# Quantising split between ScalarE and VectorE, and output weights' parts in two buffers, in an eight-layer gated stack

**Profile.** One profiled execution on the slowest core, in us unless ns is written; L12 is line 12 of the kernel. 1 busy time (PEld: TensorE's weight loads), 2 busy tenths in 40 slices (PEclk: granted clock), 3 DMA queues, 4 the chain that ended last, 5 costly groups with the idle time before them and its releaser, 6 DMA issues. The chain is left out here.

```text
span 1738.7 us, 27579 instructions
## 1 busy us (share of the span) xinstructions
PE 1557.3 (90%) x9560; PEld 930.5 (54%) x9560; DVE 1199.9 (69%) x2221; ACT 1075.7 (62%) x1922; POOL 1014.5 (58%) x702
## 2 busy tenths in 40 slices
PE   2798999999999999689789999999977889999778
PEld 0375666666666653335555555555423767675333
DVE  7446678787877787773566767676654577779664
ACT  1338878777788774331487877777771376657251
POOL 6627758667677664443466776577642266646261
PEclk9899999999999999899999999999998999999888
DMA  3214456465554455500145543554351156556510
GB/s 121 115 62 102 110 128 147 92 152 139 105 143 98 104 126 113 209 0 21 83 109 134 137 122 89 135 136 95 82 125 66 47 127 148 109 109 130 154 80 25
DMA packets 245610, 188.30 MB, mean 108 GB/s; under 512 B 23728, under 2 KB 237104, under 8 KB 238304
## 3 DMA queue, kind: packets, MB, share of 16 engines
q1 hardware_dynamic: 236624, 146.17, 36.0%
q10 hardware_dynamic: 8848, 40.37, 7.2%
HBM read 76.35 MB, written 1.05 MB: 45 GB/s over the span
## 5 line engine op out<-in xcount | busy, mean ns | idle before, releaser
L1035 POOL TENSOR_TENSOR l1x_probs<-l1x_exp,l1x_probs 128x768 bf16<-128x768 f32 x128 | 233.5, 1828 | 101.5 <-ACT l1x_probs L747 101.3
L1035 POOL TENSOR_TENSOR l2x_probs<-l2x_exp,l2x_probs 128x512 bf16<-128x512 f32 x128 | 163.7, 1282 | 128.4 <-ACT l2x_probs L747 128.4
L739 ACT ACTIVATE l1x_exp<-psum,l1x_exp_bias,l1x_q_scale 128x768 f32<-128x768 f32 x128 | 126.6, 989 | 118.7 <-DVE l1x_exp_bias L926 117.5
L31 PE MATMUL psum<-round_weights_hi,context_T_hi 128*128 128x256 bf16 (+1 forms) x640 | 172.2, 269 | 10.8 <-PEq L1577 6.1
L33 PE MATMUL psum<-round_weights_hi,context_T_lo 128*128 128x256 bf16 (+1 forms) x640 | 172.2, 269 | 0.0
L32 PE MATMUL psum<-round_weights_lo,context_T_hi 128*128 128x256 bf16 (+1 forms) x640 | 172.1, 269 | 0.0
L1040 POOL TENSOR_TENSOR round_weights_lo<-round_weights,round_weights_hi 128x1024 bf16<-128x1024 f32 (+1 forms) x60 | 124.3, 2076 | 70.7 <-ACT round_weights_hi L780 70.7
L1035 POOL TENSOR_TENSOR l3x_probs<-l3x_exp,l3x_probs 128x768 bf16<-128x768 f32 x64 | 116.5, 1824 | 75.5 <-ACT l3x_probs L747 75.5
L739 ACT ACTIVATE l2x_exp<-l2x_exp,l2x_exp_bias 128x512 f32<-128x512 f32 x128 | 91.8, 717 | 96.0 <-DVE l2x_exp_bias L918 94.7
L747 ACT ACTIVATE l1x_probs<-l1x_exp 128x768 bf16<-128x768 f32 x128 | 136.7, 1068 | 1.0
L924 DVE TENSOR_REDUCE l1x_score_max<-psum 128x1 f32<-128x768 f32 x128 | 121.8, 952 | 15.1 <-PE psum L33 14.9
(11 more groups left out here) (375 smaller groups left out, 4787.2 us busy)
## 6 DMA issues: line engine op xcount, KB each, us to landing
l1x_pT<-l1x_prob_blocks SPq DMA_DIRECT2D x504, 96.0 KB, 2.3
l2x_pT<-l2x_prob_blocks SPq DMA_DIRECT2D x504, 64.0 KB, 2.0
l3x_pT<-l3x_prob_blocks SPq DMA_DIRECT2D x248, 96.0 KB, 2.3
round_weights<-l_qkv_dram ACTq DMA_DIRECT2D x12, 1536.0 KB, 6.9
l1x_wo_raw<-l_wo_dram ACTq DMA_DIRECT2D x7, 1024.0 KB, 4.7
l2x_wo_raw<-l_wo_dram ACTq DMA_DIRECT2D x7, 1024.0 KB, 5.5
round_weights<-l_qkv_dram SPq DMA_DIRECT2D x4, 1536.0 KB, 10.2
l3f_w_raw<-l_w_dram SPq DMA_DIRECT2D x6, 1024.0 KB, 13.8
```

What stands on the lines that cost most here:

```text
L31: pe.matmul(out, lh, rh, start=first, stop=False)
L739: act.activation(E[:], E[:] if self.rope else c.ps[:, lo:hi], ACT.Exp, bias=self.bias[:, i:i + 1], scale=scale, accum_out=self.sums[:, i:i ...
L1035: pool.tensor_tensor(low, self.E[u % 3][:], high, ALU.subtract).then_inc(self.p_lo, 1)
```

**Starting point.**

| what | value |
|---|---|
| three runs | 1740.25, 1742.48, 1743.17 us |
| median | 1742.48 us |
| profiled execution, its own time | 1740.48 us |
| its span in the trace | 1738.7 us |
| busy, TensorE | 1557.3 us (90%) |
| busy, VectorE | 1199.9 us (69%) |
| busy, ScalarE | 1075.7 us (62%) |
| busy, GpSimd | 1014.5 us (58%) |
| mean granted TensorE clock | 0.96 |

**Reference program.**

```python
def fake_quant(x, scale, zp):
    q = jnp.clip(jnp.round(x / s + z), 0.0, 255.0)
    return (q - z) * s
x = x + tanh(g_xattn[0]) * matmul(fake_quant(layernorm(x)), fake_quant(ctx))   # L0 product
x = x + tanh(g_ffn[0])   * lora_experts(layernorm(x))
x = x + tanh(g_xattn[1]) * attention1(layernorm(x), ctx)    # 8 rounds, normed q and k: l1x
x = x + tanh(g_ffn[1])   * sparse_rows(layernorm(x))
x = x + tanh(g_xattn[2]) * attention2(layernorm(x), ctx)    # 8 rounds, rotated q and k, mask: l2x
x = x + tanh(g_ffn[2])   * gated_lora(layernorm(x))
x = x + tanh(g_xattn[3]) * attention3(layernorm(x), ctx)    # 4 rounds: l3x
x = x + tanh(g_ffn[3])   * routed_experts(layernorm(x))
```

**Modification.** In the first block ScalarE now does the scale, the offset and the lower bound in one pass (`Relu` with scale and bias) for each of the 4 tiles of `x` and the 8 of the context; VectorE does the rest in two passes; GpSimd quantises nothing. The context's rows come in two transfers, and the products of each batch follow that batch's column sums. The split of the transposed context (`context_T`) goes from the first block to the second, behind the weights' splits there. In the second and third attention (`l2x`, `l3x`) the output weights' parts alternate between their own pair and the memory of `x_normed`, they are split 6 slots earlier, and in `l2x` two turns and two splits of `round_weights` move by one or two slots. `l1x` keeps its slots and one pair.

```diff
-        def quantise_context(eng, link, k, done):
-
-            v = q2f[:, k, :]
-            link(eng.tensor_scalar(v, ctx_nat[:, k, :], inv[:, 1:2], qs[:, 3:4], ALU.mult, ALU.add))
-            link(eng.tensor_scalar(v, v, 0.0, 255.0, ALU.max, ALU.min))
-            eng.tensor_scalar(q2[:, k, :], v, ROUND, -ROUND - 128.0, ALU.add, ALU.add).then_inc(done, 1)
...
             def _(pool):
...
-                for k in range(BY_VECTOR, NB * KT):
-                    quantise_context(pool, pool_link, k, q2_done_pool)
-                for d in range(DC):
-                    pool.wait_ge(ctxT_hi, d + 1)
-                    pool.tensor_tensor(c.ctxT[1][:, d, :], ctxT_raw[:, d, :], c.ctxT[0][:, d, :],
-                                       ALU.subtract).then_inc(ctxT_lo, 1)
...
             def _(act):
...
+                for t in range(NT):
+                    ln.wait_normed(act, t + 1)
+                    act.activation(q1f[:, t, :], c.xn[:, t, :], ACT.Relu, bias=qs[:, 1:2], scale=inv[:, 0:1])\
+                       .then_inc(q1_floored, 1)
+                for k in range(NB * KT):
+                    if k % KT == 0:
+                        act.wait_ge(loaded_ctx[k // KT], 16)
+                    act.activation(q2f[:, k, :], ctx_nat[:, k, :], ACT.Relu, bias=qs[:, 3:4], scale=inv[:, 1:2])\
+                       .then_inc(q2_floored, 1)
...
             def _(dve):
...
                 for t in range(NT):
-                    ln.wait_normed(dve, t + 1)
-                    link(dve.tensor_scalar(q1f[:], c.xn[:, t, :], inv[:, 0:1], qs[:, 1:2], ALU.mult, ALU.add))
-                    link(dve.tensor_scalar(q1f[:], q1f[:], 0.0, 255.0, ALU.max, ALU.min))
-                    link(dve.tensor_scalar(q1f[:], q1f[:], ROUND, -ROUND, ALU.add, ALU.add))
-                    dve.tensor_scalar(q1[:, t, :], q1f[:], -128.0, 0.0, ALU.add, ALU.add,
+                    dve.wait_ge(q1_floored, t + 1)
+                    link(dve.tensor_scalar(q1f[:, t, :], q1f[:, t, :], 255.0, ROUND, ALU.min, ALU.add))
+                    dve.tensor_scalar(q1[:, t, :], q1f[:, t, :], -ROUND - 128.0, 0.0, ALU.add, ALU.add,
                                       accum_out=rs[:, t:t + 1]).then_inc(q1_done, 1)
...
-                for k in range(BY_VECTOR):
-                    quantise_context(dve, link, k, q2_done)
+                for k in range(NB * KT):
+                    dve.wait_ge(q2_floored, k + 1)
+                    link(dve.tensor_scalar(q2f[:, k, :], q2f[:, k, :], 255.0, ROUND, ALU.min, ALU.add))
+                    dve.tensor_scalar(q2[:, k, :], q2f[:, k, :], -ROUND - 128.0, None, ALU.add).then_inc(q2_done, 1)
...
-        self.turn_slots = (9, 11, 13) if rope else (9, 13)
+        self.turn_slots = (8, 10, 13) if rope else (9, 13)
...
-        self.wo_splits = {0: 0, 1: 1} if rope else {0: 0, 2: 1}
-        self.qkv_splits = {0: 0, 4: 1, 5: 2} if rope else {0: 0, 3: 1, 5: 2}
+        self.wo_splits = {0: 0, 2: 1}
+        self.wo_at = self.PV + 4 if norm else self.PV - 2
+        self.qkv_splits = {0: 0, 2: 1, 4: 2} if rope else {0: 0, 3: 1, 5: 2}
...
-        self.wait(act, self.wo_made, 4 * GROUP * r - (2 if part == 0 and r else 0))
+        if self.norm:
+            self.wait(act, self.wo_made, 4 * GROUP * r - (2 if part == 0 and r else 0))
+        else:
+            self.wait(act, self.wo_made, 4 * GROUP * (r - 1))
...
-        r, at = divmod(s - self.PV - 4, 16)
+        r, at = divmod(s - self.wo_at, 16)
...
-            self.wo_raw, self.wo = sb("wo_raw", [P, GROUP, D]), pair("wo", [P, GROUP, D])
+            self.wo_raw = sb("wo_raw", [P, GROUP, D])
+            self.wos = [pair("wo", [P, GROUP, D])] * 2
+            if not self.norm:
+                self.wos[1] = [c.xn[:, 2 * i:2 * i + 2, :].bitcast(BF16).rearrange("p t (m n) -> p (t m) n", n=D)
+                               for i in range(2)]
...
# second block: GpSimd behind the low parts of its weights, ScalarE behind the high parts
+                for d in range(DC):
+                    pool.wait_ge(ctxT_hi, d + 1)
+                    pool.tensor_tensor(c.ctxT[1][:, d, :], ctxT_raw[:, d, :], c.ctxT[0][:, d, :],
+                                       ALU.subtract).then_inc(ctxT_lo, 1)
...
+                for d in range(DC):
+                    act.activation(c.ctxT[0][:, d, :], ctxT_raw[:, d, :], ACT.Copy).then_inc(ctxT_hi, 1)
```

More of the change, by code:

```diff
@@ L170, in wait_parts, with setup_and_quant_product @@
         self.wait_lo(eng, DC)
-def setup_and_quant_product(nc, core, a):
+def setup_and_quant_product(nc, core, a, ctxT_raw):
     c = core
     KT = SC // P
-    BY_VECTOR = 5
     ln = LayerNorm(c, turn=False)
[L179 to L182, removed]
+    loaded_x, loaded_small, loaded_ctxT = (c.sem(n) for n in ("loaded_x", "loaded_small", "loaded_ctxT"))
+    loaded_ctx = [c.sem(f"loaded_ctx{half}") for half in range(NB)]
+    ident_steps, gates_done, q1_floored, q2_floored = (c.sem(n) for n in (
+        "ident_steps", "gates_done", "q1_floored", "q2_floored"))
     q1_done, q1_turned, q1T_done = (c.sem(n) for n in ("q1_done", "q1_turned", "q1T_done"))
@@ L185, in setup_and_quant_product @@
         "q2_done", "colsum_done", "colsum_saved", "prod_done"))
-    inv_done, q2_done_pool, q2_chain = (c.sem(n) for n in ("inv_done", "q2_done_pool", "q2_chain"))
+    inv_done = c.sem("inv_done")
     with ExitStack() as st:
         ctx_nat = c.sb("context_rows", [P, NB * KT, D], ctx=st)
-        ctxT_raw = c.sb("context_T_raw", [P, DC, NB * SC], ctx=st)
         q1 = c.sb("q1", [P, NT, D], BF16, st)
@@ L192, in setup_and_quant_product @@
         q1T = c.sb("q1_T", [P, DC, TOK], BF16, st)
-        q1f = c.sb("q1_float", [P, D], F32, st)
+        q1f = c.sb("q1_float", [P, NT, D], F32, st)
         q2f = c.sb("q2_float", [P, NB * KT, D], F32, st)
@@ L219, in _ @@
                 sp.dma_start(qs[:], a["quant"]).then_inc(loaded_small, 16)
-                sp.dma_start(ctx_nat[:], a["context"]).then_inc(loaded_ctx, 16)
+                for half in range(NB):
+                    tiles = slice(half * KT, (half + 1) * KT)
+                    sp.dma_start(ctx_nat[:, tiles, :], a["context"][:, tiles, :]).then_inc(loaded_ctx[half], 16)
                 sp.dma_start(ctxT_raw[:], a["context_T"]).then_inc(loaded_ctxT, 16)
@@ L255, in _ @@
                 act.activation(c.gates[:], gin[:], ACT.Tanh).then_inc(gates_done, 1)
[L256 to L259, removed]
+                act.wait_ge(inv_done, 1)
+                for t in range(NT):
[7 more added lines that the diff above has]
+                       .then_inc(q2_floored, 1)
                 for d in range(DC):
@@ L266, in _ @@
                 link = Chain(dve, c)
+                dve.wait_ge(loaded_small, 32)
+                dve.reciprocal(inv[:], qs[:, 0:4:2]).then_inc(inv_done, 1)
+                link(dve.tensor_scalar(cz[:], qs[:, 1:4:2], -1.0, 128.0, ALU.mult, ALU.add))
+                link(dve.tensor_scalar(kcc[:], cz[:, 0:1], cz[:, 1:2], float(SC), ALU.mult, ALU.mult))
                 dve.wait_ge(loaded_x, 16)
                 ln.vector_norm(dve)
[L269 to L273, removed]
                 dve.wait_ge(gates_done, 1)
@@ L278, in _ @@
                 for t in range(NT):
-                    ln.wait_normed(dve, t + 1)
-                    link(dve.tensor_scalar(q1f[:], c.xn[:, t, :], inv[:, 0:1], qs[:, 1:2], ALU.mult, ALU.add))
-                    link(dve.tensor_scalar(q1f[:], q1f[:], 0.0, 255.0, ALU.max, ALU.min))
-                    link(dve.tensor_scalar(q1f[:], q1f[:], ROUND, -ROUND, ALU.add, ALU.add))
-                    dve.tensor_scalar(q1[:, t, :], q1f[:], -128.0, 0.0, ALU.add, ALU.add,
-                                      accum_out=rs[:, t:t + 1]).then_inc(q1_done, 1)
-                    dve.wait_ge(q1_done, t + 1)
-                    link(dve.tensor_scalar(rs2[:, t:t + 1], rs[:, t:t + 1], cz[:, 1:2], None, ALU.mult))
-                dve.wait_ge(loaded_ctx, 16)
-                for k in range(BY_VECTOR):
-                    quantise_context(dve, link, k, q2_done)
+                    dve.wait_ge(q1_floored, t + 1)
+                    link(dve.tensor_scalar(q1f[:, t, :], q1f[:, t, :], 255.0, ROUND, ALU.min, ALU.add))
+                    dve.tensor_scalar(q1[:, t, :], q1f[:, t, :], -ROUND - 128.0, 0.0, ALU.add, ALU.add,
+                                      accum_out=rs[:, t:t + 1]).then_inc(q1_done, 1)
+                for k in range(NB * KT):
+                    dve.wait_ge(q2_floored, k + 1)
+                    link(dve.tensor_scalar(q2f[:, k, :], q2f[:, k, :], 255.0, ROUND, ALU.min, ALU.add))
+                    dve.tensor_scalar(q2[:, k, :], q2f[:, k, :], -ROUND - 128.0, None, ALU.add).then_inc(q2_done, 1)
+                dve.wait_ge(q1_done, NT)
+                link(dve.tensor_scalar(rs2[:], rs[:], cz[:, 1:2], None, ALU.mult))
                 for b in range(NB):
@@ L313, in _ @@
                     for k in range(KT):
-                        n = b * KT + k
```

(32 more changed lines are left out.)

**Predicted.** VectorE was taken to set the first block's end and TensorE to bound the second attention. Savings of 16 (first block), 15 (second attention) and 1 us (third) sum to 32, giving 1710.5 us, range 1702 to 1722.

**Outcome.** Faster: a run takes 1.7% less time than it did.

The changed kernel takes 1711.17 us (median of 4 runs, 1710.37 to 1714.09) against 1741.49 for the kernel before on the same chip: a ratio of 0.9828, 95% interval 0.9811 to 0.9845. Run once more beside the kernel before on another chip it gave 1713.69 against 1736.67 us, ratio 0.9866 (0.9837 to 0.9895). So it is faster by 23 to 30 us.

| block | before, us | after, us | difference |
|---|---|---|---|
| quantised product | 49.22 | 32.03 | -17.2 |
| LoRA experts | 48.67 | 50.17 | +1.5 |
| attention `l1x` | 601.89 | 599.57 | -2.3 |
| sparse rows | 120.99 | 119.88 | -1.1 |
| attention `l2x` | 494.12 | 490.33 | -3.8 |

What follows compares the result with a forecast made beforehand.

Steps and rivals of the forecast that it cites:

- the first block: Quantised product: VectorE's stretch from first quantising pass to last addition falls from 36.6 to about 21 us, saving some 16.
- the three context tiles that waited on GpSimd: First block before the change: three context tiles wait on GpSimd, named within VectorE's 36.6 us stretch.
- the moved split would be hidden in the second block: Second block: the context's split, 9.06 us on GpSimd, is hidden because TensorE first makes the base weights' products.
- In the second attention TensorE is the bound, so its waits are the stage's loss: Second attention: ending TensorE's waits for output weights' and round's weights' low parts returns 15 of 20.3 us.
- The two waits: Second attention, TensorE: 13.9 us for output weights' low parts should end; 6.4 for the round's weights may half end.
- The strongest way to the other side: Both attentions: 24 earlier splits, 2.27 us each, delay probabilities' low parts, 54 us more, about 1760 us; chance of slower 0.02.
- The third attention: Third attention: TensorE lost only 1.5 us to the output weights' split; 1 us counted as gain.

**Why the total was right and one of its terms was wrong.**

**The main cause of the gain is the first block, and it was sized nearly right.** VectorE sets the end of that block. The forecast was that it would go from 36.6 to about 21 us from the first quantising pass to the last addition, saving 16 us; it took 18.9 us, and the block shrank by 17.2 us (49.2 to 32.0). With the quantising and the move of the transposed context's split changed alone, and the attentions as before, the kernel was 18.6 us faster (1717.9 against 1736.5 us), which is most of the change's 23 to 30. VectorE's three stretches in the block went from 11.8 to 4.3 us (the tiles of `x`), from 15.1 to 6.4 (its context tiles) and from 9.7 to 8.3 (the sums behind them), where 4.9, 7.3 and 8.7 were forecast. Two causes lie in this. One is GpSimd as a neighbour: with the split of the transposed context put back on GpSimd in the first block, that block took 38.9 us, about 7 longer, because four VectorE passes of 0.43 us took 2.2 to 2.35 each beside GpSimd's four subtractions; four passes of 2.2 to 2.35 us stand in the kernel before too. The other 10.4 us (49.2 less 38.9) are the rest of the block's change: the passes given to ScalarE and saved, no tile on GpSimd, the transfers in halves and the reordered products, taken together; they weren't told apart. The prediction also named the three context tiles that waited on GpSimd; GpSimd ended them at 27.3 us, 12 us ahead of VectorE's last tile, so the block's end did not wait for them. The Trainium skill, SBUF — State Buffer, section "Who interferes with whom", says that VectorE and GpSimd share one pair of SBUF ports, which VectorE takes in its two-port modes (a copy or a `tensor_scalar` can enter them), and that whichever instruction issues first holds the pair for its whole length while the other is blocked. The trace agrees: each slow pass is about as long as one subtraction (9.10 us for four), and VectorE's passes return to 0.41 us when the last has ended.

**That the moved split would be hidden in the second block was nearly right.** TensorE waited 0.6 us for the experts' coefficients. The prediction looked at GpSimd's next result; what came late was VectorE, whose tiny operations (128 x 2, 64 x 8) took about 2 us each instead of 0.17 beside the subtractions. The wait is under half of the block's 1.5 us more. The rest can't be put down to the split: with the split back in the first block the second block still took 49.4 us, 0.8 more than the 48.7 before, and in another kernel with the same two blocks as the change it took 49.0.

**The step that failed: "In the second attention TensorE is the bound, so its waits are the stage's loss", with 15 of 20.3 us to come back.** The stage shrank by 3.8 us only, from 494.1 to 490.3. The two waits did end (13.9 us for the output weights' low parts to none; the round's weights from 9.7 us over the whole stage to 1.6). In their place TensorE waited 11.2 us instead of 1.8 for the turned keys' low parts, 7.2 instead of 4.4 for the transposed probabilities, and some 6.6 us more for key rows and in issue. These parts come from a chain of ScalarE, GpSimd and VectorE. That this chain runs nearly level with TensorE, and that the old waits had given it time to catch up, fits these numbers and is argued, not shown as a whole. One part of it was tested: with GpSimd's splits in this stage cut to a few columns the stage took 480.7 us, 9.8 less than the changed kernel's 490.5 on that chip, and the keys' wait fell from 11.1 to 6.3: GpSimd's work is a good part of what now sets the pace, though not the whole; what makes the other 6.3 us wasn't settled. The slots matter as much as the buffer. With the turns (the slots in which keys and queries are transposed) alone put back the stage took 502.8 us, and with the output weights' one pair of buffers and old slots alone put back 505.2: either of the two without the other is 9 to 11 us slower in this stage than the kernel before (the moved splits of the round's weights are in both), and only all together gain.

**The strongest way to the other side did not come.** It was that each of 24 earlier splits would hold up a probability's low part, 54 us more in all; the stage with 16 of them got shorter. (Its sum took 36 us as saved where the forecast's own terms give 32.)

**The third attention was put at 1 us and can't be told from nothing.** It took 287.3 us before and 285.2 after, but with its old code in two other kernels 285.5 and 290.1 us.

**The total met the forecast by luck.** The forecast took 32 us off 1742.5; the medians lie 31.3 below that figure, at 1711.2. The two profiled executions are 26.4 us apart: 17.2 in the first block (16 forecast), 1.5 lost in the second (nothing forecast), 3.8 in the second attention (15), 2.0 in the third (1) and 4.8 in three blocks that the change leaves as they were (2.3, 1.1 and 1.4). The other 4.9 us are between the profiled executions and the medians (2.0 before, and 2.9 after, as the profiled execution of the changed kernel was the slowest of its four, 1714.1 us), and no trace shows where they lie. So a term that was 11 us too large was made up by some 10 us that are not the change's work; on another chip the same kernel took 1713.7 us and the gain was 23.

**TensorE's clock accounts for a part of what the unchanged blocks gave.** The first attention, whose code is the same, took 601.9, 599.6, 597.9, 598.8, 597.8, 601.8, 598.7 and 598.5 us in eight profiled executions. The first two are the kernel before and after, and their windows show where the clock was lower. Columns: stretch and us; busy us and instructions of TensorE, its weight load, VectorE, ScalarE, GpSimd; granted clock; DMA share; GB/s. The kernel before:

```profile
97.90:129.90 32.00, 29.75 (x276) 25.89 (x277) 15.29 (x32) 16.02 (x36) 11.16 (x15) 1.00 0.22 84
129.90:161.90 32.00, 27.49 (x218) 20.36 (x215) 21.96 (x37) 27.21 (x49) 25.58 (x18) 0.95 0.33 87
161.90:193.90 32.00, 26.98 (x195) 18.20 (x196) 19.80 (x36) 24.66 (x46) 18.91 (x13) 0.95 0.53 107
193.90:620.00 426.10, 423.93 (x2997) 278.71 (x2996) 339.01 (x565) 331.74 (x594) 303.13 (x188) 1.00 0.54 123
620.00:650.00 30.00, 26.46 (x139) 12.94 (x137) 23.93 (x41) 22.91 (x39) 20.67 (x13) 0.89 0.55 125
650.00:699.80 49.80, 43.39 (x199) 17.95 (x196) 40.17 (x63) 21.56 (x31) 20.29 (x12) 1.00 0.55 105
```

The changed kernel:

```profile
82.20:114.20 32.00, 29.73 (x264) 25.53 (x265) 14.49 (x30) 15.19 (x35) 9.57 (x14) 0.95 0.23 84
114.20:146.20 32.00, 27.60 (x231) 20.78 (x228) 22.05 (x37) 27.34 (x50) 26.47 (x18) 1.00 0.32 84
146.20:178.20 32.00, 27.69 (x200) 19.19 (x200) 21.39 (x39) 25.50 (x48) 20.60 (x14) 0.95 0.57 115
178.20:604.30 426.10, 423.95 (x2998) 278.66 (x2996) 338.51 (x564) 332.61 (x596) 302.99 (x188) 1.00 0.54 123
604.30:634.30 30.00, 26.47 (x145) 13.21 (x144) 25.67 (x44) 23.70 (x40) 21.45 (x12) 0.94 0.61 137
634.30:681.80 47.50, 41.09 (x187) 16.80 (x185) 37.90 (x59) 19.87 (x29) 18.85 (x11) 1.00 0.54 103
```

All stretches but the last are of the same length in both, so the 2.3 us show in the last one. In the long middle the clock is full (2.4 GHz) in both. At the stage's start and end, where TensorE has pauses (27 us busy of 32), the clock falls to its half level for a few microseconds (0.50 from 632 to 636 us in the kernel before). The time by which the granted clock fell short of full in this block (one less the granted share, times the length, summed over windows of 2 us) is 6.8 us before and 5.1 after, which is 1.7 of its 2.3 us. In the last block it is 15.4 and 13.3 us, enough for its 1.4 us. In the sparse-rows block it is 12.0 and 11.9, so the 1.1 us there have another cause, which wasn't found. Nor is the clock the whole of the first attention's spread: a shortfall of 3.4 us went with 597.8, 597.9 and 598.8 us, and one of 1.7 with 598.5. The second attention's 3 to 4 us are not the clock's: at the same shortfall of 10.2 us its old code took 494.1 and 493.8 us and the changed code, in the kernel with the context's split put back, 490.7.

**What to carry to other kernels.**

A pass on VectorE with both ends in SBUF can be priced by what GpSimd does at that moment: 0.43 us alone and 2.2 beside a subtraction of that length here, and a tiny copy suffered as much as a large pass, though not every operation did; so look at what GpSimd runs beside a short serial chain, not only at when GpSimd's own result is needed. Waits of a busy engine are not yet what ending them brings: ask whether the engines that feed it can deliver sooner, or would be the next to be waited for. Here 3.8 us came of 20.3, a fifth, where three quarters had been counted. Move the slots of a software pipeline together, since one half of a good move can be worse than none, and check a stage's gain against the spread of stages that weren't changed.

**What was unexpected of the hardware.**

VectorE and GpSimd took turns one instruction at a time: with GpSimd's subtractions back to back in the first block, VectorE was neither shut out for all 9.1 us nor sharing time, but got exactly one pass through for each subtraction (2.35, 2.23, 2.34, 2.23 us). In the second block, `TENSOR_TENSOR` on 16 columns with both inputs in SBUF took 1.21 us beside the same four subtractions where it had taken 0.18, while the `RECIPROCAL` of 128 x 2 ahead of it stayed at 0.17, and so did the reduction that reads PSUM.
